# First stage of a two-layer state-space kernel: load order, work order, and the place where the merge weights are folded

**Profiler page.** How to read it: one execution, slowest core, us unless ns; L and a number is a source line. 1 busy time by engine, 2 the same in 40 slices (tenths; PEclk the granted TensorE clock), 3 DMA queues, 4 the chain that set the end, 5 groups by cost and what they waited for, 6 DMA issues and landing times.

```text
span 3141.9 us, 41885 instructions; the slowest of 8 cores (3075.4 to 3141.9 us)
## 1 busy us (share of the span) xinstructions
PE 2437.6 (78%) x13184; PEld 1705.8 (54%) x13184; DVE 2666.5 (85%) x2393; ACT 2368.1 (75%) x3849; POOL 2360.4 (75%) x870
## 2 busy tenths in 40 slices
PE   4987787887787878877878878888776799872279
PEld 1554666666566666666666666665666322431269
DVE  3846999999999999999999999999999654799534
ACT  1347998898999898988998988999988333388412
POOL 1317999999999999999999999999999453401430
PEclk6789999999999999999999999999999655775579
DMA  4141111111111111111111111111111772446420
GB/s 133 53 145 37 48 45 47 55 34 55 55 41 55 45 44 55 45 44 55 44 52 55 34 55 55 34 61 45 34 45 59 164 178 64 134 167 232 155 78 10
DMA packets 89466, 223.99 MB, mean 71 GB/s; under 512 B 14324, under 2 KB 20190, under 8 KB 88319
## 3 DMA queue, kind: packets, MB, share of 16 engines
q1 hardware_dynamic: 85024, 208.34, 21.5%
q0 software_dynamic: 4224, 12.98, 1.4%
HBM read 144.56 MB, written 76.71 MB: 70 GB/s over the span
## 4 chain that ended last, share of the span: by engine, by line
POOL 53%; PE 19%; DVE 12%; issue 8%; ACT 3%; DMA 2%; SPq 2%; DVEq 0%; POOLq 0%; ACTq 0%
POOL arena L712 51%; DVE arena L1154 8%; PE bank L1563 4%; PE bank L1485 3%; PE bank L1486 3%; DVE arena L1241 2%; PE bank L1399 1%; ACT arena L995 1%; PE bank L1529 1%; POOL carry L700 1%; POOL arena L695 1%; SPq L519 1%; DMA arena<-in_win 1%; PE bank L1408 1%; PE bank L1548 1%
## 5 line engine op out<-in xcount | busy, mean ns | idle before, releaser
L1154 DVE TENSOR_TENSOR_SCAN arena<-bank,carry,arena 128x512 f32<-128x512 f32 x1728 | 2059.5, 1262 | 85.7 <-ACT bank L892 63.6
L712 POOL TENSOR_TENSOR arena<-arena 128x3072 f32<-128x3072 f32 x288 | 1935.3, 6720 | 0.7 <-issue 0.5
L1434 PE MATMUL bank<-cst,arena 128*128 128x128 f32 x10368 | 1317.9, 283 | 357.2 <-DVE arena L1154 336.6
L1434 PEld LDWEIGHTS bank<-cst,arena 128*128 128x128 f32 x10368 | 1200.9, 146 | 697.3 <-DVE arena L1154 552.3
L892 ACT ACTIVATE bank<-arena,aneg 128x512 f32<-128x512 f32 x1728 | 1194.2, 691 | 138.8 <-DVE arena L1154 135.1
L902 ACT ACTIVATE arena<-bank,cct 128x384 f32<-128x384 f32 x1152 | 651.0, 565 | 73.2 <-PE bank L1434 72.7
L1429 PE MATMUL bank<-arena,cst 128*128 128x512 f32 x648 | 355.4, 633 | 5.0 <-ACT arena L874 4.8
L695 POOL TENSOR_TENSOR arena<-arena 128x512 f32<-128x512 f32 x108 | 138.3, 1281 | 55.0 <-DVE arena L1142 55.0
L1241 DVE TENSOR_TENSOR_SCAN arena<-arena 128x768 f32<-128x768 f32 x88 | 155.0, 1803 | 7.3 <-DMA h_d<-arena 3.1
L1529 PE MATMUL bank<-arena 96*128 96x384 f32 x288 | 130.0, 614 | 33.3 <-DVE arena L1224 31.5
L1563 PE MATMUL bank<-y,w 128*128 128x384 f32 x576 | 115.0, 351 | 43.9 <-issue 43.9
(11 more groups left out here) (133 smaller groups left out, 1924.9 us busy)
## 6 DMA issues: line engine op xcount, KB each, us to landing
arena<-bc_d SPq DMA_DIRECT2D x144, 512.0 KB, 3.8
h_d<-arena SPq DMA_DIRECT2D x96, 384.0 KB, 2.4
arena<-u_d SPq DMA_DIRECT2D x54, 256.0 KB, 3.8
arena<-u_d SPq DMA_DIRECT2D x54, 128.0 KB, 4.0
z_d<-arena SPq DMA_DIRECT2D x18, 256.0 KB, 2.2
u_d<-arena SPq DMA_DIRECT2D x4, 1152.0 KB, 6.7
yf_d<-arena SPq DMA_DIRECT2D x18, 256.0 KB, 3.9
yb_d<-arena SPq DMA_DIRECT2D x18, 256.0 KB, 3.9
```

What stands on the lines that cost most here:

```text
L712: pool.tensor_tensor(dbu[:, g % DBU_RING, :, :], du[:, c % 2, :, :], b, ALU.mult).then_inc(dBu_ready, 1)
L1154: dve.tensor_tensor_scan(h[:, g % H_RING, k, :], DA[k % 2][:, :], dbu[:, g % DBU_RING, k, :], carry[:, n, k:k + 1], ALU.mult, ALU.add).the ...
L1434: return pe.matmul(to, of, ident, start=first, stop=True, is_transpose=True, skip_group_check=True)
```

**Old kernel.**

| | before |
|---|---|
| median of 3 runs | 3129.0 us (3123.42 to 3132.21) |
| the profiled execution's own time | 3143.71 us |
| its span, slowest core (core 1) | 3141.9 us |
| PE busy | 2437.6 us (78%) |
| DVE busy | 2666.5 us (85%) |
| ACT busy | 2368.1 us (75%) |
| POOL busy | 2360.4 us (75%) |

**Task.**

```python
# layer 0: input projection, 3x3 depthwise convolution, SiLU, then a selective scan
xz = jnp.einsum('bchw,ce->bhwe', x, W_in) + b_in
xx, z = jnp.split(xz, 2, axis=-1)
xc = silu(depthwise3x3(xx, w_dw) + b_dw)
xl = four directions of xc                      # each L x 192, L = 9216
... selective scan with 16 states, sum of the ways, layer norm, * silu(z), @ W_out
# layer 1: four scans with shared weights, merged
y1..y4 = _s6(s1..s4, xw, xb, bcw, bcb, dw, db, yw, yb)   # ends with h*C @ yw.T + yb
y_cat = jnp.concatenate([y1, y2, y3, y4], axis=-1)       # 1024 channels
y_merged = y_cat @ mw.T + mb
gate = sigmoid(y_cat @ gw.T + gb)
out = (y_merged * gate) @ ow.T + ob
```

**Patch.** In the first stage SyncE's queue begins with the image, now in six pieces; the weights of the norm, of the convolution and of z go out on ScalarE's queue, and the other weights follow the image. The padded and normalised image is written half by VectorE, half by ScalarE. TensorE makes the first ten projections, then three blocks of z, then the other ten projections. The folding leaves the first stage. In the second layer it is done in four parts, one direction each, between blocks 1, 6, 11 and 16 of the second channel half: TensorE makes eight products with a single column and four with 512 columns, ScalarE copies two results of 128x512, and SyncE loads and stores 512 KB for each part.

```diff
         @block.sync
         def _(sp):
...
-            sp.dma_start(ybt[:, :], yb).then_inc(merge_parts_in[0], 16)
-            sp.dma_start(p_yw, yw.rearrange("(k p) m -> p k m", p=128)).then_inc(merge_parts_in[0], 16)
-            for half, arrived in enumerate(merge_parts_in):
-                part = wt[half * 2 * LAT:(half + 1) * 2 * LAT, :]
-                sp.dma_start(p_wt[:, 4 * half:4 * half + 4, :], part.rearrange("(k p) m -> p k m", p=128)).then_inc(arrived, 16)
-            for half, arrived in enumerate(image_in):
-                at = bass.ds(half * L // 2, L // 2)
+            for i, arrived in enumerate(image_in):
+                at = bass.ds(i * L // IMAGE_PIECES, L // IMAGE_PIECES)
                 sp.dma_start(xr[:, at], x[0, :, at]).then_inc(arrived, 16)
-            for to, of in ((cst[:, :], const), (aneg[:, :], alog), (vec[:, :], v192), (wz[:, :], win[0:C, D:2 * D])):
-                sp.dma_start(to, of).then_inc(norm_weights_in, 16)
+            sp.wait_ge(pads_zeroed, 1)
+            sp.dma_start(p_xp[C:C + 1, :, :], inner.rearrange("o (h w) -> o h w", w=PW)).then_inc(edge_in, 16)
             loads = [
                 (dps[:, :, :], dp), (wdl[:, :], wdel), (wo[0:128, 0, :], wout[0:128, :]), (wo[0:64, 1, :], wout[128:D, :]),
...
-                (obt[:, :], ob), (taps[:, :, :], wdv), (picked[:, :], pick),
+                (obt[:, :], ob), (ybt[:, :], yb), (picked[:, :], pick),
...
             for to, of in loads:
                 sp.dma_start(to, of).then_inc(weights_in, 16)
-            sp.dma_start(p_wa, wdw[:, 0:128].unsqueeze(0).broadcast_to([C + 1, 9, 128])).then_inc(conv_weights_in, 16)
-            sp.dma_start(p_wi, win[:, 0:D]).then_inc(conv_weights_in, 16)
-
-            sp.wait_ge(pads_zeroed, 1)
-            sp.dma_start(p_xp[C:C + 1, :, :], inner.rearrange("o (h w) -> o h w", w=PW)).then_inc(edge_in, 16)
...
-            sp.wait_ge(merge_weight_copied, 8)
-            sp.dma_start(mf_d, p_mf.rearrange("p k m -> p (k m)")).then_inc(merge_weight_stored, 16)
             for c in range(Z_EARLY):
                 store_z(c)
...
-            sp.wait_ge(merge_weight_stored, 16)
             sp.wait_ge(sets_stored, 64)
...
+            def load_merge_part(d):
+                part = wt[d * LAT:(d + 1) * LAT, :].rearrange("(k p) m -> p k m", p=128)
+                wait(sp, merge_weight_stored, 16 * d)
+                sp.dma_start(l_wt, part).then_inc(merge_part_in, 16)
+
+
+            def store_merge_part(d):
+                sp.wait_ge(merge_weight_copied, 2 * (d + 1))
+                sp.dma_start(mf_d[:, 2 * d * 2 * LAT:(2 * d + 2) * 2 * LAT], l_wt.rearrange("p k m -> p (k m)")) \
+                    .then_inc(merge_weight_stored, 16)
+
             sp.dma_start(x1_d[0], xr).then_inc(x1_stored, 16)
+            sp.dma_start(l_yw[:, :, :], yw.rearrange("(k p) m -> p k m", p=128)).then_inc(yw_in, 16)
+            load_merge_part(0)
             for n, (ct, d, s) in enumerate(scans):
+                for part in range(NDIR):
+                    if n == fold_turn(part):
+                        store_merge_part(part)
+                    if n == fold_turn(part) + 2 and part + 1 < NDIR:
+                        load_merge_part(part + 1)
                 for r in range(2 * n, 2 * n + 2) if n < NS else ():
 
...
                 if n + 1 == first_half:
 
+                    sp.wait_ge(merge_weight_stored, 16 * NDIR)
                     sp.dma_start(m_w.rearrange("p k m -> p (k m)"), mf_d).then_inc(merge_weights_in, 16)
                 sp.dma_start(h_d[ct][DIRS[d], :, s * SW:(s + 1) * SW], l_h[:, n % HRING, :]).then_inc(l1_stored[n % HRING], 16)
...
 
-            for i in range(8):
-                act.wait_ge(merge_weight_psum, i + 1)
-                act.copy(p_mf[:, i, :], bank[i % 4][:, :]).then_inc(merge_weight_copied, 1)
+            for to, of in ((cst[:, :], const), (vec[:, :], v192), (wz[:, :], win[0:C, D:2 * D]), (aneg[:, :], alog)):
+                act.dma_start(to, of).then_inc(norm_weights_in, 16)
+            act.dma_start(p_wi, win[:, 0:D]).then_inc(conv_weights_in, 16)
+            act.dma_start(taps[:, :, :], wdv).then_inc(conv_weights_in, 16)
+            act.dma_start(p_wa, wdw[:, 0:128].unsqueeze(0).broadcast_to([C + 1, 9, 128])).then_inc(conv_weights_in, 16)
             act.wait_ge(norm_weights_in, 64)
 
             act.activation(aneg[:, :], aneg[:, :], ACT.Exp).then_inc(A_exped, 1)
@@ -798,6 +812,13 @@
 
             group_std(0)
             act.preload_act_table(ACT.Silu)
+
+            act.wait_ge(z_weights, 1)
+            act.wait_ge(pads_zeroed, 1)
+            for i in range(IMAGE_PIECES // 2, IMAGE_PIECES):
+                act.wait_ge(image_in[i], 16)
+            act.activation(p_xp[0:C, HH + 1:H + 1, 1:W + 1], xr[:, HH * W:L].rearrange("c (h w) -> c h w", w=W), ACT.Identity,
+                           scale=gn[:, 3:4], bias=gn[:, 4:5]).then_inc(padded_ready, 1)
...
-            for c in range(Z_EARLY):
-                silu_z(c)
-
...
-            act.wait_ge(merge_bias_psum, 1)
-
-            for i in range(2 * XB):
+            def copy_projection(i):
                 act.wait_ge(projection_psum, i + 1)
                 act.copy(p_x2[:, i // XB, i % XB * XR:(i % XB + 1) * XR, :],
                          bank[2 + i % 2][:, 0:XR * PW].rearrange("p (h w) -> p h w", w=PW)).then_inc(projection_copied, 1)
+
+            for i in range(XB):
+                copy_projection(i)
+            for c in range(Z_EARLY):
+                silu_z(c)
             act.wait_ge(conv_weights_ready, 1)
-            act.wait_ge(merge_weight_stored, 16)
             act.copy(taps_hi, p_wa).then_inc(taps_high, 1)
+            for i in range(XB, 2 * XB):
+                copy_projection(i)
             act.wait_ge(edge_in, 16)
-            act.wait_ge(padded_ready, 1)
+            act.wait_ge(padded_ready, 2)
             high_rows(0)
             for r2 in range(NR // 4):
...
+
+                for d in range(NDIR):
+                    if r == fold_round(d):
+                        for ct in range(NPASS):
+                            act.wait_ge(merge_weight_psum, d + 1)
+                            act.copy(l_wt[:, ct, :], bank[6 + ct][:, :]).then_inc(merge_weight_copied, 1)
+
...
             gates(1, 0)
             gates(1, 1)
+            copy_merge_part(1)
             for s in range(NS):
                 copy_columns(0, 2, s)
                 copy_columns(0, 3, s)
                 for r in range(2 * s + 2, 2 * s + 4):
                     if r < NR:
                         gates(1, r)
+                        copy_merge_part(r)
             for s in range(NS):
...
-            dve.wait_ge(merge_parts_in[0], 48)
-            dve.tensor_scalar(p_wb, p_wt[:, 0, :], ybt[:, 0:1], None, ALU.mult).then_inc(merge_bias_step, 1)
-            for k in range(1, 8):
-                dve.wait_ge(merge_bias_step, k)
-                if k == 4:
-                    dve.wait_ge(merge_parts_in[1], 16)
-                dve.scalar_tensor_tensor(p_wb, p_wt[:, k, :], ybt[:, k % 2:k % 2 + 1], p_wb, ALU.mult, ALU.add) \
-                    .then_inc(merge_bias_step, 1)
-
-            for half in range(2):
-                dve.wait_ge(image_in[half], 16)
-                for c in range(half * NCH // 2, (half + 1) * NCH // 2):
+            for i in range(IMAGE_PIECES):
+                dve.wait_ge(image_in[i], 16)
+                for c in range(i * NCH // IMAGE_PIECES, (i + 1) * NCH // IMAGE_PIECES):
                     dve.bn_stats(bnst[:, 6 * c:6 * c + 6], xr[:, c * T:(c + 1) * T])
 
...
+            dve.wait_ge(pads_zeroed, 1)
+            dve.tensor_scalar(p_xp[0:C, 1:HH + 1, 1:W + 1], xr[:, 0:HH * W].rearrange("c (h w) -> c h w", w=W), gn[:, 3:4],
+                              gn[:, 4:5], ALU.mult, ALU.add).then_inc(padded_ready, 1)
...
-            dve.wait_ge(conv_weights_in, 32)
+            dve.wait_ge(conv_weights_in, 48)
             dve.tensor_tensor(p_wa, p_wa, p_wi[:, 0:128].unsqueeze(1).broadcast_to([C + 1, 9, 128]), ALU.mult) \
                 .then_inc(conv_weights_ready, 1)
-            dve.wait_ge(pads_zeroed, 1)
-
-            dve.tensor_scalar(p_xp[0:C, 1:H + 1, 1:W + 1], xr.rearrange("c (h w) -> c h w", w=W), gn[:, 3:4],
-                              gn[:, 4:5], ALU.mult, ALU.add).then_inc(padded_ready, 1)
-
-            dve.wait_ge(weights_in, 16 * LOADS)
-            dve.tensor_tensor(wx[:, 0, :, :], wx[:, 0, :, :], wx[:, 1, :, :], ALU.add)
-            dve.tensor_scalar(wdl[:, :], wdl[:, :], 0.5, None, ALU.mult)
-            dve.tensor_tensor(dps[:, :, 0:2], dps[:, :, 0:2], dps[:, :, 2:4], ALU.add)
-            dve.drain()
-            dve.tensor_tensor(dsum[:, :], dps[:, :, 0], dps[:, :, 1], ALU.add)
-
-            dve.wait_ge(merge_bias_psum, 1)
-            dve.tensor_tensor(bmf[:, :], bank[0][:, 0:4], bmt[:, :], ALU.add).then_inc(merge_bias, 1)
-            dve.wait_ge(A_exped, 1)
```

(97 more changed lines are left out.)

**Effect.** The kernel needs nearly the same time, 0.48% more.

The changed kernel takes 3141.22 us (median of 7 runs, 3138.48 to 3163.19), the kernel before 3129.25 us in its 7. The ratio is 1.0048, 95% interval 1.0025 to 1.007: it became slower by about 12 us, where 12 us less had been forecast, and the time lies outside the forecast range. The profiled execution took 3163.19 us, its slowest core (core 7) 3161.2 us. In some executions the cores of one die show a lower granted clock and the time is longer (the profiled 3143.71 us of the kernel before, and 3143.70 and 3146.02 us of its later repetition, are such), and the ratios leave these out.

The account below looks back on a forecast made before the run. The prediction took the convolution weights' load to bound the first stage and VectorE the second layer. A gain of 29 us less a folding cost of 17 us made 12 us faster: 3117 us, range 3101 to 3134.

Parts of the forecast that it names:

- the bias sums: Second layer, at the end: the bias additions raise the folding's likeliest cost from 16 to 17 us.
- one block with the first projection: First stage: projections, TensorE convolution and VectorE's nine multiply-adds all shift with the projection start; gain is 77.2 us less the new start.
- what bounds the first stage: First stage: everything waits for the convolution weights, which land at 70.7 us; the first projection starts at 77.22 us.
- when the projections start: First stage: new start at 40 to 57 us, likeliest 48, a gain of about 29 us.
- its sentence on the other side: Both stages: taps starved, projections at 60 us (gain 17); four parts at low clock, ScalarE late (cost 27); 3139 us.
- an early issue: First stage: on ScalarE's queue the spread taps start early, but share one DMA engine with the image and other weights.
- the cost of a part: Second layer: each part delays VectorE 1 to 5 us, slightly more with late column copies; sum 12 to 22, likeliest 16.
- the forecast of 6 to 10: Second layer: TensorE time in us for one part's 8 matmul instructions of 512 columns and 16 of one column.
- the 5 of the forecast: Second layer: some 5 us of slack in the 7.8 us between a block's products beginning and VectorE coming to it.
- The chance of 0.14 for slower: Whole kernel: chance 0.14 of slower, beside 0.58 for faster by over 0.3% and 0.28 for within 0.3%.

Follow-up runs that it names:

- second profile of the kernel before: The kernel before, with no edit, profiled again in a later session: 3123.97 us in the profiled run, median 3131.27 us over 7 runs of that session.
- the first profile: The kernel before, with no edit, in its original profiled execution: 3143.71 us, against a median of 3129.25 us in its 7 runs.

**Why the prediction was wrong.**

**The cause of the outcome.** The change gave about 16 to 20 us in the first stage and took 25 in the second layer. With the folding's products, their copies and the bias sums left out of the second layer, and its transfers kept, the kernel took 3117.98 us instead of 3141.22, and the stretch from the loop's second half to the merge weights fell from 206.8 to 181.2 us. The products stand between blocks of a loop in which VectorE has 108.4 us of work in 109.2 us; with them the same work takes 132 to 136 us. In the first stage they had cost TensorE and ScalarE time that both had to spare: a load was waited for there anyway, and TensorE stood for 27 us before its first projection.

**The closed account**, against the second profile of the kernel before: selective scan starts 15.8 us earlier (20.5 against the first profile, in which one die was late), 4.3 us of that are lost again up to the loop's second half, and the stretch from there to the merge weights is 25.2 us longer (206.8 against 181.6). Sum 13.7 us slower; measured 12.0. Against the first profile the sum is 7.3 us: two profiles of one kernel differ by 6.4 us at this point, so the account closes no better than that. The 4.3 us also show that the rest of the kernel does not move as one block with the first projection: 17.6 us there are 15.8 at the scan and 11.5 at the loop's second half; the cause of this stays open.

**Right: what bounds the first stage.** The prediction said that everything in the first stage waits for the convolution weights, and that the rest of it moves as one block with the first projection. The first projection moved from 77.22 to 59.60 us, 17.6 us, and the scan's start by 16 to 20. Splitting that one load in the old kernel, with all else as it was, moved the start to 58.43 us and the time to 3108.03 us: in the old kernel, too, this one load held the stage, and the change gained by issuing it some 20 us earlier (19.87 us against about 40). Order and folding come next: with the load split in both, the projections start at 39.56 us in the new order and at 58.43 in the old one, and the scan 18.7 us earlier; how much of that is order and how much the folding was not taken apart, and it is less than the 25 us that the folding costs in the second layer.

**Missed in size: when the projections start.** The forecast was 48 us, within 40 to 57, for a gain of 29 us; it was 59.60 us. The load has 97 rows, moves at a flat 20 GB/s, and shares that one lane with other loads of 97 rows. The forecast had named the sharing, but counted on an early issue, and put a start at 60 us only into its sentence on the other side. The term that failed is this wait for the lane. ScalarE was held 15.42 us by the issue of a load of 9 KB while the image came in, so that the taps were issued only at 19.87 us; and two other loads with 97 rows, 72.8 KB and 291 KB, were ahead of them until 34 to 35 us. Then the taps alone took 25 us, 34.1 to 59.1 us. Split into 96 rows and 1 in the changed kernel, most of the same load moved in 2 us (0.40 MB), and the start fell to 39.56 us; the small rest of it still stood behind the other two loads and came in at 38.8 us. The Trainium skill, "DMA: Bandwidth & Descriptors", section "Why a DMA increments its semaphore by 16 and not by 1", states that a DMA uses the largest number of engines up to 16 that divides the size of the outermost dimension on both of its sides, so 96 partitions use 16 and 127 use one; 97 is a prime. The flat 20 GB/s of the whole load, and the 0.40 MB in 2 us once it was split, agree. The same page of the Trainium skill, section "Issuing engines are not separate DMA queues", says that loads issued by different engines end up on the same 16 DMA engines and interleave. The trace agrees: the taps stood on ScalarE's own queue and still waited behind the 291 KB on SyncE's; from 22 to 32 us ScalarE's queue moved 0.05 MB beside 0.39 MB on SyncE's.

**Missed in size: the cost of a part.** The forecast was 1 to 5 us for each part, about 7 for the first, and 16 in all, 17 with the bias. VectorE's waits for the gates were 3.3, 3.0, 9.6 and 2.7 us, and those for late column copies 2.55, 0.62, 2.54 and 0.64: 24.9 us. The products took 5.4 us at a granted clock of 1.00 (the first part) and 8.8 to 8.9 at 0.60 to 0.61 (the others), about the forecast of 6 to 10, and 8.8 us with waits of 3.0 and 2.7 leave a slack near 6, about the 5 of the forecast. The term that failed is the third part, 12.1 us with its second delay where 1 to 5 had been allowed. What was missing is a wait for data: the third part's load was issued 4.87 us before its products could start, while TensorE stood 5.55 us. With stores and loads two scans earlier VectorE's wait there fell to 3.4 to 4.7 us, from 8.6 to 10.6 over the eight cores. And two of the four parts stand at an odd block, right ahead of ScalarE's copies of columns, so each delays VectorE a second time by 2.5 us.

**Right: the bias sums.** Four additions of 0.15 to 0.17 us, about 1 us on the path.

**The chances.** Both misses had the same sign, and either alone would have left the kernel about as fast as before. The chance of 0.14 for slower treated them as unlikely together, though the sentence on the strongest other way had both, with 3139 us. That this lies 2 us from the measured time is in part luck: it had all four parts at the low clock, while the first ran at the high one, and it had no late load.

**What to carry to other kernels.**

Before moving work away from a wait, take the waited-for load apart: how many rows it has, at what rate it lands, what stands in front of it. Here one load of 97 rows held the first stage before and after the change, and splitting it as 96 and 1 in the old kernel alone gave 3108.03 us, 23 us better than that kernel's 3131.27 and 33 us better than the whole change. Work that fills an idle stage is cheap even where it looks expensive; here the same work in a loop whose bound engine is 99% busy cost nearly all of its time beyond a block's slack, plus what its own load was late.

**What the runs showed of the hardware.**

- Issuing a load is not free for the engine that issues it. ScalarE was held 15.42 us at the issue of 9 KB while the image was coming in, and 9.23 us at the issue of 4.5 KB behind the split taps. In the second case this was on the path. In the kernel before, the same 9 KB were issued on SyncE's queue at 32.81 us, after the image, and took 2.27 us.
- Two queues took turns where their loads seem to share one DMA engine. In the changed kernel, between 22 and 32 us, ScalarE's queue sent 13 or 14 packets of 768 bytes in every 2 us and SyncE's queue 13 or 14 of 3072 bytes: equal in packets, one to four in bytes. Alone, packets of 512 bytes moved at 20 GB/s, one in some 26 to 29 ns.
- In every profile the last stage takes 183 to 213 us on the cores of one die and 148 to 152 on the other (163 and 164 on two of its cores in one profile), and on the slower die TensorE nearly stops for a while early in it. Core 7 of the changed kernel (start us, length us, instruction, idle time before):

```profile
2988.72 0.48 PE L1595 MATMUL bank<-y,w 128*128 128x384 f32 x1 [2.87 <-issue]
2992.11 0.48 PE L1595 MATMUL bank<-y,w 128*128 128x384 f32 x1 [2.91 <-issue]
2995.47 0.48 PE L1595 MATMUL bank<-y,w 128*128 128x384 f32 x1 [2.88 <-issue]
```

The windows of 30 us on core 7 and on core 0, a core of the other die (columns as above):

```profile
2980.00:3010.00 30.00, 5.76 (x14) 3.52 (x12) 0.00 (x0) 0.00 (x0) 20.83 (x23) 0.50 0.50 144
```

```profile
2980.00:3010.00 30.00, 30.00 (x170) 29.38 (x169) 15.74 (x29) 8.40 (x15) 22.99 (x24) 1.00 0.51 144
```

One matmul in 3.4 us in the rows, 14 in 30 us, at a granted clock of 0.50, with no wait that the profile shows, against 170 matmuls in the same 30 us at 1.00. It happens with and without the change (the last stage took 196.6 us on core 1 of the kernel before, 213.3 on core 7 of the changed one, 150.1 on its core 0). In the runs of the changed kernel the slower die is that of cores 4 to 7; in those of its three variants (products left out, taps split, loads earlier), and of the kernel before, it is that of cores 0 to 3, so which die it is does not go with the change. The stop sets which core is slowest, and its length varies from run to run. Its cause was not tried and stays open; it is why the sums here are made at the point where the merge weights are ready.
- The time from the start of the selective scan to the loop's second half, which no edit touches, was 2492.5 to 2502.5 us in the means of the seven profiles; the longest was that of the changed kernel with the split taps. This too stays open.
